# Rows brought back in pieces, a normalisation moved into its consumer, and flag stores moved behind a gather stage, in a four-layer graph network

## The chip, the cores and the metric

One Trainium2 chip; the program runs on one core. The metric is the device time of one execution in microseconds (us). The program has one launch and takes all inputs from the chip's memory (DRAM); the result, 6250 x 256 float32, goes back there.

## What is computed

N = 6250 nodes with D = 256 features, E = 100000 edges sorted by destination. Every layer adds its result to the node rows x:

```python
h = maximum(layernorm(x), 0);  x = x + L0(h)   # attention over 4 heads, gather of two rows for each node
h = maximum(layernorm(x), 0);  x = x + L1(h)   # graph convolution: sum over the edges of (h @ W)[src] * norm
h = maximum(layernorm(x), 0);  x = x + L2(h)   # edge attention, then a feed-forward
h = maximum(layernorm(x), 0);  x = x + L3(h)   # graph attention, 8 heads, and a last layernorm
```

Inside layer 2, after the attention over the edges:

```python
x = h + alpha * (attn.reshape(n, D) @ Wo + bo)          # h: the normalised rows that the layer took in
xn = layernorm(x) * ln2_g + ln2_b
x = x + beta * (gelu(xn @ W1 + b1) @ W2 + b2)
```

Inside layer 3, after the attention: `layernorm(h + attn + bias) * gamma + beta`.

## The kernel before, in words

The nodes are cut into NT = 49 tiles of 128; the rows of a tile lie on the 128 partitions, so that all rows fill one buffer `xr` of 49 x 256 float32 for each partition (6272 KB in all). The program is a list of stages. Each is a block with a program for each engine that it uses; at the end of a block all five engines meet in a barrier. A helper's DMA program runs on SyncE (SP). `load` (L1419) issues its list of DMAs and waits until all have landed. `ticks` (L71) writes a loop over the tiles, unrolled by U, with earlier stages of the same loop delayed by some ticks. `Chain` makes VectorE wait for each of its own instructions.

Five parts matter here.

- `run_flags` (L926) works out, on VectorE, where the runs of equal destinations begin, in a tile `flags` of 104 x 8 x 131 float32. SyncE then stores it eight times, once for each head, to `runs` in DRAM (L960). Those stores are waited for only much later, by `k.s_runs` ahead of layer 1. Next comes the load `ld0` (w0t, w1t and two spread vectors), `fold_attention` (L1812), and the projection of layer 0.
- `layer0_edges` (L825): SyncE loads `l_er`, GpSimd issues two indirect gathers for each tile (L860, L862; 98 in all), and VectorE works on a group of seven tiles when its gathers have landed (L886 to L902).
- The attention over the edges (`attention_edges`) uses the space of `xr` for its own tiles. So `xr` is stored to `x_dram` before it and loaded again after it: in `ld3` for layer 2 and in `ld5` for layer 3.
- After the edges of layer 2: `ld3`, eleven DMAs with the rows first; `fold_gain` (L1456: 32 small matmuls with the weights of W1 as the loaded matrix, then the weights are scaled); `denominators` (L1800, L1802); `normalized` p14 (L510: y = Relu(xr * rs + nb) on ScalarE for 49 tiles); `attention_output` (L1496); `row_stats`; `feed_forward`. In `attention_output` GpSimd adds the bias row to y (L1515), VectorE multiplies the sums by the denominators (L1526), TensorE turns the tile (L1561), ScalarE copies it (L1550), TensorE multiplies by Wo (L1570), VectorE adds to y (L1535) and takes the statistics (L1541).
- After the edges of layer 3: `ld5` (rows, bias3t, gamma3t, beta3t), `denominators`, and `layer3_rows` (L1680): ScalarE normalises (L1691), GpSimd adds the bias row (L1700), VectorE multiplies (L1708), adds (L1717) and takes statistics (L1723).

## Time and profile before

| | |
|---|---|
| time, median of 3 runs | 5262.77 us (5258.1 to 5263.76) |
| profiled execution: time | 5273.07 us |
| profiled execution: span | 5271.2 us |
| mean granted TensorE clock | 0.831 of full speed |
| busy, share of the span | PE 65%, VectorE (DVE) 61%, GpSimd (POOL) 55%, PE weight load 48%, ScalarE (ACT) 45% |

The profile is of one execution; its starts are in us from the start of the span. The time of that execution is 1.9 us above its span. "PEclk" or granted clock is the share of full speed that TensorE was allowed in a stretch. SyncE's rows are the issues of DMAs: their length is the time that the engine stood in the issue, not that of the transfer.

### The profile page before, as it was taken

How to read it: one execution, taken by the hardware profiler on the slowest of the kernel's cores; microseconds unless marked ns; L12 is line 12 of the kernel's file. 1: busy time of each engine (PE TensorE's matmuls, PEld its weight loads, DVE VectorE, ACT ScalarE, POOL GpSimd, SP SyncE). 2: the span in 40 equal slices, each digit the busy share in tenths (PEclk: the TensorE clock that was granted, in tenths of full speed). 3: DMA queues.
4: the chain of work that ended last, by engine and by line, in shares of the span. 5: the costliest groups of instructions: out<-in, count | busy, mean ns of one | idle time of the engine just before them, and what ended most of it. 6: DMA issues, size and time to landing. Idle time of an engine off the chain costs nothing. (4 is left out here: it accounts for less than half of the span.)

```text
span 5271.2 us, 90053 instructions
## 1 busy us (share of the span) xinstructions
PE 3425.7 (65%) x15000; PEld 2519.5 (48%) x15001; DVE 3203.6 (61%) x6949; ACT 2383.5 (45%) x6815; POOL 2877.1 (55%) x2869
## 2 busy tenths in 40 slices
PE   1042666666664677777777777489984777777760
PEld 0031455555553555555555455269973444444430
DVE  6534455555555568888888888372224666666649
ACT  2132555555552325555555555533342555555553
POOL 2134577777773036666666666150006777777736
PEclk9976888989896888888898988699996777777775
DMA  4321566666673256666667766300024444444431
GB/s 131 91 74 52 154 191 194 187 195 195 189 196 110 107 175 203 205 206 206 205 203 207 210 202 199 116 1 0 0 90 129 135 136 136 133 136 135 134 105 49
DMA packets 548134, 754.21 MB, mean 143 GB/s; under 512 B 203411, under 2 KB 421873, under 8 KB 547533
## 3 DMA queue, kind: packets, MB, share of 16 engines
q0 software_dynamic: 154832, 464.50, 31.4%
q1 hardware_dynamic: 393212, 288.80, 17.7%
q14 instruction: 68, 0.55, 0.0%
q8 instruction: 22, 0.36, 0.0%
HBM read 625.45 MB, written 129.11 MB: 143 GB/s over the span
## 5 line engine op out<-in xcount | busy, mean ns | idle before, releaser
L1301 PE MATMUL e_sum<-xr 128*128 128x264 f32 x3328 | 1298.3, 511 | 362.5 <-ACT e_sum L1352 199.0
L1083 POOL DMA_INDIRECT e_got<-t_kv,srct x832 | 898.6, 1080 | 521.4 <-DVE xr L1245 321.1
L1301 PEld LDWEIGHTS e_sum<-xr 128*128 128x128 f32 x3328 | 695.0, 237 | 581.9 <-issue 485.5
L1083 POOL DMA_INDIRECT e_got<-t_xp,srct x832 | 826.3, 993 | 259.0 <-issue 248.1
L1394 ACT ACTIVATE acc<-e_sum x1664 | 646.2, 388 | 709.0 <-PE e_sum L1301 628.4
L678 POOL DMA_INDIRECT l_got<-t,srct x832 | 826.5, 993 | 253.6 <-issue 186.0
L763 PE MATMUL l_sum<-l_got,l_sel 128*128 128x256 f32 x1664 | 582.0, 457 | 364.0 <-DMA l_got<-t,srct 334.3
L1322 PE MATMUL e_pq<-acc,xr 128*128 x1664 | 538.6, 456 | 83.3 <-DVE xr L1271 56.8
L811 ACT ACTIVATE acc<-l_sum x832 | 318.7, 383 | 535.4 <-PE l_sum L763 416.9
L763 PEld LDWEIGHTS l_sum<-l_got,l_sel 128*128 128x128 f32 x1664 | 307.4, 218 | 445.1 <-issue 429.0
L1245 DVE TENSOR_TENSOR xr<-e_got,e_ex 128x1056 f32<-128x1056 f32 x416 | 517.4, 1244 | 0.0
L1322 PEld LDWEIGHTS e_pq<-acc,xr 128*128 128x128 f32 x1664 | 373.0, 230 | 203.0 <-issue 134.1
L1258 DVE TENSOR_TENSOR xr<-e_got,xr 128x1024 f32<-128x1024 f32 x208 | 252.8, 1216 | 148.6 <-DMA e_got<-t_kv,srct 148.4
L1352 ACT ACTIVATE e_sum<-xr 128x264 f32 (+1 forms) x836 | 328.5, 393 | 15.2 <-POOL xr L1079 15.2
L1352 ACT ACTIVATE e_sum<-e_zeros 128x264 f32 (+1 forms) x836 | 327.0, 391 | 7.1 <-POOL e_zeros L1079 7.0
L797 ACT ACTIVATE l_sum<-l_zeros 128x256 f32 (+1 forms) x836 | 319.9, 383 | 11.5 <-POOL l_zeros L674 11.4
L1271 DVE TENSOR_TENSOR xr<-xr,e_pq 128x512 f32<-128x512 f32 x416 | 278.3, 677 | 23.9 <-PE e_pq L1322 18.0
L598 PE MATMUL p_pj_t<-ident,p_pj_z 128*128 128x128 f32 x392 | 82.7, 296 | 297.7 <-ACT p_pj_z L571 296.7
L731 DVE CAST l_turned<-l_pr 128x512 bf16<-128x512 f32 x208 | 143.8, 691 | 194.2 <-PE l_pr L781 176.5
L1276 DVE TENSOR_REDUCE xr<-xr 128x32 f32<-128x1024 f32 x208 | 251.3, 1208 | 0.2
L1079 POOL MEMSET e_zeros<- 128x264 f32 x1 | 0.3, 318 | 435.0 <-POOLq L1978 435.0
L585 DVE COPY p_pj_zt<-p_pj_t 128x256 f32<-128x256 f32 x196 | 83.2, 425 | 213.0 <-PE p_pj_t L598 212.7
(303 smaller groups left out, 5737.4 us busy)
## 6 DMA issues: line engine op xcount, KB each, us to landing
e_selt<-one_hot_rows SPq DMA_DIRECT2D x416, 128.0 KB, 4.0
l_ef<-in_edge_attr_dram SPq DMA_DIRECT2D x832, 32.0 KB
one_hot_rows<-l_turned SPq DMA_DIRECT2D x208, 128.0 KB
one_hot_columns<-l_selb SPq DMA_DIRECT2D x208, 128.0 KB
e_selb<-one_hot_columns SPq DMA_DIRECT2D x208, 128.0 KB, 3.8
l_got<-t,srct POOLq DMA_INDIRECT x832
layer_edge_part<-l_ep SPq DMA_DIRECT2D x52, 256.0 KB
xr<-layer_edge_part SPq DMA_DIRECT2D x52, 256.0 KB, 2.8
```

The source lines that it names most:

```text
L678: pool.indirect_dma_start(got[:, t % R, :], None, table, bass.IndirectOffsetOnAxis(k.src[:, t:t + 1], 0)).then_inc(s_got[t % R // 2], 16)
L763: nc.tensor.matmul(banks[:, ds(at[0][u % IN_PE], D)], sel[:, u % 8, :], got[:, u % R, :], start=False, stop=True, skip_group_check=True).t ...
L797: clear = lambda at: nc.scalar.activation(banks[:, at], zeros[:, :], ACT.Copy).then_inc(s_clear, 1)
L811: nc.scalar.activation(k.acc[:, ds(slot, D)], banks[:, ds(last, D)], ACT.Copy).then_inc(s_acc, 1)
L1083: pool.indirect_dma_start(got[:, t % U, :], None, table, bass.IndirectOffsetOnAxis(k.src[:, t:t + 1], 0)).then_inc(s_got[t % U // 4], 16)
L1245: nc.vector.tensor_tensor(wgt[:, slot % RING:slot % RING + 4, :].rearrange("p s (h c) -> p s h c", h=H), got[:, slot:slot + 4, first:].rea ...
L1258: nc.vector.tensor_tensor(prod[:, slot % 8:slot % 8 + 4, :].rearrange("p s (h c) -> p s h c", h=H), got[:, slot:slot + 4, 0:D].rearrange(" ...
L1271: nc.vector.tensor_tensor(two, two, pq[:, m * 512:m * 512 + 2 * D], ALU.mult).then_inc(s_mul, 1)
L1301: nc.tensor.matmul(banks[:, ds(own_bank[0][a % IN_PE], AW)], sel[:, a % RING, :], wgt[:, a % RING, :], start=False, stop=True, skip_group_ ...
L1322: last = nc.tensor.matmul(pq[:, 2 * n * D // 2:2 * n * D // 2 + D], one_hot, k.acc[:, ds(tile + AW, D)], start=True, stop=True)
L1352: clear = lambda at: nc.scalar.activation(banks[:, at], zeros[:, :], ACT.Copy).then_inc(s_clear, 1)
L1394: nc.scalar.activation(k.acc[:, ds(slot, AW)], banks[:, ds(last, AW)], ACT.Copy).then_inc(s_acc, 1)
```

## The change

Three edits.

1. The eight stores of the flags leave `run_flags` and are issued by SyncE in `layer0_edges`, behind its two small loads. The tile with the flags was already kept until after layer 1's projection.
2. `ld3` and `ld5` give way to `bring_back`: SyncE issues the rows as five DMAs (12, 12, 12, 12 and 1 tiles), each with a semaphore of its own, and then the rest of the list, and the block ends without a wait for any landing. The users wait: ScalarE for a piece of rows ahead of tiles 0, 12, 24, 36 and 48; in layer 2 VectorE and TensorE for wot, bot and alpha (s_w 48) at their start; in layer 3 GpSimd for the three spread vectors at its start. ScalarE's loops in both stages are written out for all 49 tiles.
3. In layer 2 the stage `normalized` p14 is gone; ScalarE's program in `attention_output` does a tile's Relu ahead of its wait for the turned tile, and GpSimd's add waits for it (s_norm). `fold_gain` moves behind `attention_output`, with a block of its own ahead of it in which SyncE waits for the seven other loads (s_ff). alpha is issued third after the rows instead of second to last.

```diff
 # layer0_edges, SyncE
                 for n, a in enumerate((src, dst)):
                     sp.dma_start(er[:, n, :], a[0:NPAD].rearrange("(t p) -> t p", p=P)).then_inc(s_ld, 16)
+                for h in range(H):
+                    sp.dma_start(k.runs.ap().rearrange("(r s h) n -> r s h n", s=CF, h=H)[:, :, h, :],
+                                 k.flags[:, :, :]).then_inc(k.s_runs, 16)
 # run_flags, SyncE
-                sp.wait_ge(s_v, 10)
-                for h in range(H):
-                    sp.dma_start(k.runs.ap().rearrange("(r s h) n -> r s h n", s=S, h=H)[:, :, h, :],
-                                 flags[:, :, :]).then_inc(k.s_runs, 16)
+def bring_back(nc, k, xr, s_rows, pairs, s_pairs):
+    with nc.Block() as block:
+        @block.sync
+        def _(sp):
+            for n, s in enumerate(s_rows):
+                cs = slice(n * BACK * D, min(NT, (n + 1) * BACK) * D)
+                sp.dma_start(xr[:, cs], k.x_dram.ap()[:, cs]).then_inc(s, 16)
+            for (tile, source), s in zip(pairs, s_pairs):
+                sp.dma_start(tile, source).then_inc(s, 16)
 # attention_output, GpSimd
                     t = it * U + u
+                    pool.wait_ge(s_norm, t + 1)
                     nc.gpsimd.tensor_tensor(y[:, ds(t * D, D)], y[:, ds(t * D, D)], bo, ALU.add).then_inc(s_bias, 1)
 # attention_output, VectorE and TensorE
+                dve.wait_ge(s_w, 48)
+                pe.wait_ge(s_w, 48)
 # attention_output, ScalarE
                     t = it * U + u
+                    if t % BACK == 0:
+                        act.wait_ge(s_rows[t // BACK], 16)
+                    nc.scalar.activation(y[:, t * D:(t + 1) * D], xr[:, t * D:(t + 1) * D], ACT.Relu,
+                                         bias=k.nb_x[:, t:t + 1], scale=k.rs_x[:, t:t + 1]).then_inc(s_norm, 1)
                     act.wait_ge(s_t, t + 1)
                     wait(act, s_o, t - 1)
                     nc.scalar.activation(at[:, u % 2, :], pt[u % 2][:, 0:D], ACT.Copy).then_inc(s_at, 1)
-                ticks(act, NT, U, 0, body)
+                for t in range(NT):
+                    body(t // U, t % U)
 # layer3_rows: ScalarE the same wait for a piece and the same written-out loop; GpSimd
+                pool.wait_ge(s_w, 48)
 # layer 2, the list of stages
-            load(nc, "ld3", [(xrv, k.x_dram.ap()), (wot[:, :, :], rows_of(wo)), (bot[:, :], spread(bo)), (wf1t[:, :, :], rows_of(wf1)),
-                             (bf1t[:, :], column(bf1)), (wf2t[:, :, :], rows_of(wf2, FT)), (bf2t[:, :], spread(bf2)),
-                             (gain[:, :], column(ln2_g)), (shift[:, :], column(ln2_b)), (al_[:, :], spread(alpha)),
-                             (be_[:, :], spread(beta))])
+            bring_back(nc, k, xrv, s_rows,
+                       [(wot[:, :, :], rows_of(wo)), (bot[:, :], spread(bo)), (al_[:, :], spread(alpha)),
+                        (wf1t[:, :, :], rows_of(wf1)), (bf1t[:, :], column(bf1)), (wf2t[:, :, :], rows_of(wf2, FT)),
+                        (bf2t[:, :], spread(bf2)), (gain[:, :], column(ln2_g)), (shift[:, :], column(ln2_b)),
+                        (be_[:, :], spread(beta))], [s_out] * 3 + [s_ff] * 7)
+            denominators(nc, "p12", k, rd[:, :])
+            attention_output(nc, k, xrv, y[:, :], wot, bot[:, :], al_[:, 0:1], rd[:, :], s_rows, s_out)
+            with nc.Block() as block:
+                @block.sync
+                def _(sp):
+                    sp.wait_ge(s_ff, 16 * 7)
             fold_gain(nc, k, "fgf", wf1t, FF, gain, shift, bf1t[:, :], True)
-            denominators(nc, "p12", k, rd[:, :])
-            normalized(nc, "p14", k, xrv, y[:, :], ACT.Relu, k.rs_x, k.nb_x, False)
-            attention_output(nc, k, y[:, :], wot, bot[:, :], al_[:, 0:1], rd[:, :])
             row_stats(nc, "p15", k, None)
 # layer 3
-            load(nc, "ld5", [(xrv, k.x_dram.ap()), (b3[:, :], spread(bias3)), (g3[:, :], spread(gamma3)), (be3[:, :], spread(beta3))])
+            bring_back(nc, k, xrv, s_rows, [(b3[:, :], spread(bias3)), (g3[:, :], spread(gamma3)),
+                                            (be3[:, :], spread(beta3))], [s_out] * 3)
             denominators(nc, "p20", k, rd[:, :])
-            layer3_rows(nc, k, xrv, y[:, :], rd[:, :], b3[:, :])
+            layer3_rows(nc, k, xrv, y[:, :], rd[:, :], b3[:, :], s_rows, s_out)
```

## Rows read from the trace of the kernel before

**Rows 1.** The page, first part: busy us of each engine, share of the span, instructions.

```profile
PE 3425.7 (65%) x15000; PEld 2519.5 (48%) x15001; DVE 3203.6 (61%) x6949; ACT 2383.5 (45%) x6815; POOL 2877.1 (55%) x2869
```

**Rows 2.** Timeline, run flags and `ld0`: start us, us, engine, line, operation.

```profile
204.59 16.26 SPq L960 DMA_DIRECT2D runs<-rf_f  x8
221.59 2.37 SPq L1425 DMA_DIRECT2D w0t<-in_L_gnn_weight_dram  x1
...
232.76 0.43 DVE L1812 TENSOR_TENSOR tmp<-w0t,att 128x256 f32<-128x256 f32 x1 [28.20 <-PEq L1421]
```

**Rows 3.** Timeline, layer 2 from `ld3` to attention_output.

```profile
3362.34 0.33 SPq L1425 DMA_DIRECT2D xr<-rows_kept  x1
...
3365.32 15.70 SPq L1425 DMA_DIRECT2D wf2t<-in_L_gnn_W_dram  x1
...
3387.27 0.43 SPq L1425 DMA_DIRECT2D beta_<-in_L_gnn_beta_dram  x1
3390.71 6.90 PEld L1470 LDWEIGHTS fgfp<-shift,wf1t 128*128 128x128 f32 x32 [31.08 <-issue]
...
3400.00 0.52 DVE L1800 TENSOR_SCALAR rd<-acc 128x392 f32<-128x392 f32 x1 [0.53 <-PEq L1464]
...
3403.67 24.17 ACT L510 ACTIVATE y<-xr,nb_x,rs_x 128x256 f32<-128x256 f32 x49 [42.89 <-PEq L1795]
3428.31 0.35 DVE L1520 TENSOR_SCALAR bot<-bot,alpha_ 128x256 f32<-128x256 f32 x1 [25.15 <-PEq L505]
```

**Rows 4.** Timeline, layer 3 from `ld5` to the first update.

```profile
5111.18 0.33 SPq L1425 DMA_DIRECT2D xr<-rows_kept  x1
...
5112.50 1.04 SPq L1425 DMA_DIRECT2D beta3t<-in_L_gnn_beta_dram  x1
...
5135.31 2.57 POOL L1700 TENSOR_TENSOR y<-y,bias3t 128x256 f32<-128x256 f32 x3 [72.49 <-ACT y L1691]
5136.44 0.86 DVE L1717 TENSOR_TENSOR y<-y,l_a 128x256 f32<-128x256 f32 x1 [0.69 <-POOL y L1700]
```

**Rows 5.** Waits of SyncE, 5111 to 5135: us in total, times, longest.

```profile
SPq L1421 <- DMA beta3t<-in_L_gnn_beta_dram: 17.0, 1, 17.0
```

**Rows 6.** Stretches: length, busy us of each engine, granted clock, DMA share, GB/s.

```profile
204.60:221.60 17.00, 0.00 (x0) 0.00 (x0) 0.00 (x0) 0.00 (x0) 0.00 (x0) 1.00 0.86 151
...
335.00:360.00 25.00, 0.00 (x0) 0.00 (x0) 10.95 (x17) 0.23 (x1) 19.52 (x19) 0.50 0.17 46
...
3391.00:3400.00 9.00, 6.70 (x32) 6.61 (x31) 1.67 (x3) 0.00 (x0) 0.00 (x0) 0.50 0.00 0
...
3504.00:3505.00 1.00, 0.00 (x0) 0.00 (x0) 1.00 (x17) 0.33 (x1) 0.00 (x0) 1.00 0.03 8
```

**Rows 7.** Timeline, the load `ld4` of layer 3 and its first user.

```profile
3875.22 0.38 SPq L1425 DMA_DIRECT2D w3p<-in_L_gnn_W_dram  x1
...
3880.05 0.42 DVE L1812 TENSOR_TENSOR tmp<-w3p,att 128x256 f32<-128x256 f32 x1 [6.21 <-PEq L1421]
```

**Rows 8.** Groups by line: 325:490; 3428:3466; 3467:3500 (two). Busy us, mean ns | idle before.

```profile
L886 DVE TENSOR_TENSOR l_lg<-l_al,acc 128x28 f32<-128x28 f32 x7 | 1.3, 188 | 73.5 <-DMA acc<-t,l_ei 73.5
...
L1526 DVE TENSOR_TENSOR ao_a<-acc,rd 128x256 f32 (+1 forms) x24 | 19.7, 828 | 0.0
...
L1526 DVE TENSOR_TENSOR ao_a<-acc,rd 128x256 f32 (+1 forms) x24 | 9.9, 411 | 0.0
L1550 ACT ACTIVATE ao_at<-ao_t 128x256 f32<-128x256 f32 x25 | 9.6, 383 | 24.4 <-PE ao_t L1561 24.4
```

**Rows 9.** DMA issues: count, KB each, median us to landing, in 185:600 and 3361:3400.

```profile
runs<-rf_f SPq DMA_DIRECT2D x8, 425.8 KB
...
xr<-rows_kept SPq DMA_DIRECT2D x1, 6272.0 KB, 17.6
```

**Rows 10.** Timeline, end of attention_output and start of the feed-forward.

```profile
3503.04 1.28 ACT L500 ACT_TABLE_LOAD   x1 [2.75 <-PEq L1508]
...
3514.95 3.65 PEld L1673 LDWEIGHTS ff_h<-ff_zt,wf1t 128*128 128x128 f32 x32
```

More of the change, by code:

```diff
@@ L48 @@
 EPS = 1e-5
+BACK = 12
 BIG = 1e30
@@ L931, in run_flags @@
     with ExitStack() as c:
-        flags = keep.enter_context(nc.sbuf_tensor("rf_f", [R, S, RW], F32))
+        k.flags = flags = keep.enter_context(nc.sbuf_tensor("rf_f", [R, S, RW], F32))
         keys = [c.enter_context(nc.sbuf_tensor(f"rf_k{n}", [R, S, P], F32)) for n in range(3)]
@@ L1493, in _, with attention_output @@
                     v(nc.vector.tensor_scalar(w[:, n, :], w[:, n, :], gain[:, n:n + 1], None, ALU.mult))
-def attention_output(nc, k, y, wo, bo, alpha, rd):
+def attention_output(nc, k, xr, y, wo, bo, alpha, rd, s_rows, s_w):
     U = 4
@@ L1505, in attention_output @@
         po = [c.enter_context(nc.psum_tensor(f"ao_o{n}", [P, 512], F32)) for n in range(2)]
-        s_row, s_bias = sem("ao_srow"), sem("ao_sbias")
+        s_row, s_bias, s_norm = sem("ao_srow"), sem("ao_sbias"), sem("ao_snorm")
         s_a, s_t, s_at, s_o, s_y = sem("ao_sa"), sem("ao_st"), sem("ao_sat"), sem("ao_so"), sem("ao_sy")
@@ L1677, in _, with layer3_rows @@
                 ticks(pe, NT, U, 3, body, 2)
-def layer3_rows(nc, k, xr, y, rd, bias):
+def layer3_rows(nc, k, xr, y, rd, bias, s_rows, s_w):
     U = 7
@@ L1690, in body @@
                     t = it * U + u
+                    if t % BACK == 0:
+                        act.wait_ge(s_rows[t // BACK], 16)
                     nc.scalar.activation(y[:, ds(t * D, D)], xr[:, ds(t * D, D)], ACT.Relu, bias=k.nb[:, ds(t, 1)],
                                          scale=k.rs[:, ds(t, 1)]).then_inc(s_n, 1)
-                ticks(act, NT, U, 0, body)
+                for t in range(NT):
+                    body(t // U, t % U)
             @block.gpsimd
             def _(pool):
+                pool.wait_ge(s_w, 48)
                 def body(it, u):
@@ L1933, in gnn_kernel @@
             rd = sb("rd2", [P, NT * H])
-            load(nc, "ld3", [(xrv, k.x_dram.ap()), (wot[:, :, :], rows_of(wo)), (bot[:, :], spread(bo)), (wf1t[:, :, :], rows_of(wf1)),
-                             (bf1t[:, :], column(bf1)), (wf2t[:, :, :], rows_of(wf2, FT)), (bf2t[:, :], spread(bf2)),
-                             (gain[:, :], column(ln2_g)), (shift[:, :], column(ln2_b)), (al_[:, :], spread(alpha)),
-                             (be_[:, :], spread(beta))])
+            s_rows = [s.enter_context(nc.semaphore(f"rows2_{n}")) for n in range(-(-NT // BACK))]
+            s_out, s_ff = s.enter_context(nc.semaphore("w_out")), s.enter_context(nc.semaphore("w_ff"))
+            bring_back(nc, k, xrv, s_rows,
[9 more added lines that the diff above has]
+                    sp.wait_ge(s_ff, 16 * 7)
             fold_gain(nc, k, "fgf", wf1t, FF, gain, shift, bf1t[:, :], True)
-            denominators(nc, "p12", k, rd[:, :])
-            normalized(nc, "p14", k, xrv, y[:, :], ACT.Relu, k.rs_x, k.nb_x, False)
-            attention_output(nc, k, y[:, :], wot, bot[:, :], al_[:, 0:1], rd[:, :])
             row_stats(nc, "p15", k, None)
@@ L1987, in gnn_kernel @@
             rd = sb("rd3", [P, NT * H])
-            load(nc, "ld5", [(xrv, k.x_dram.ap()), (b3[:, :], spread(bias3)), (g3[:, :], spread(gamma3)), (be3[:, :], spread(beta3))])
+            s_rows = [s.enter_context(nc.semaphore(f"rows3_{n}")) for n in range(-(-NT // BACK))]
+            s_out = s.enter_context(nc.semaphore("w_rows"))
+            bring_back(nc, k, xrv, s_rows, [(b3[:, :], spread(bias3)), (g3[:, :], spread(gamma3)),
+                                            (be3[:, :], spread(beta3))], [s_out] * 3)
             denominators(nc, "p20", k, rd[:, :])
-            layer3_rows(nc, k, xrv, y[:, :], rd[:, :], b3[:, :])
+            layer3_rows(nc, k, xrv, y[:, :], rd[:, :], b3[:, :], s_rows, s_out)
             row_stats(nc, "p23", k, None)
```

## The prediction

> **What bounds the kernel now.** I read the page first, then the timeline at the three places that the change touches, then the DMA and wait views of the same stretches. The page [rows 1] shows no engine above 65% of the span: the program is a chain of stages, closed one after another by a barrier of all engines, and what a stage is worth is its own length. So the question is how long each touched stage lasts and which wait ends last in it.
>
> Three stretches are nearly empty of compute. In the first [rows 2] VectorE ends the run flags at 204.6 us, then SyncE issues eight stores for 16.26 us, the barrier lets the next weight load start at 221.59, and its first user runs at 232.76. In the second [rows 3] the rows come back from 3362.34; SyncE stands 15.70 us in the issue of wf2t, and TensorE starts fold_gain at 3390.71; then ScalarE normalises 49 tiles for 24.17 us alone. In the third [rows 4] rows and three spread vectors take from 5111.18 to 5130.5: SyncE's last issue ends at 5113.54 and it waits 17.0 us more [rows 5].
>
> **Part 1, the flag stores.** They leave the path between VectorE's last flag and the next load. The load's first issue goes from 221.59 to about 205.2 (204.56 plus the 0.7 us between the end of the issues at 220.85 and 221.59): 16.4 us. The load itself now takes 232.76 - 221.59 = 11.2 us, behind stores still in transit: the DMA share is 0.86 while they are issued [rows 6]. A like load of one matrix and two vectors takes 3880.05 - 3875.22 = 4.8 us [rows 7]; with w1t's issue and data more, 5.6 us. That gives 5.6 us. Part 1: 22.0 us. Bounds of the second term: 0 if the 11.2 us were the load's own, 6.4 if it took the 4.8.
>
> In their new place the stores are queued on SyncE behind the two small loads of layer 0 and before nothing: the wait for s_runs comes after the stage. They meet GpSimd's 98 gathers. There the DMA share is 0.17 (25 us from 335) [rows 6], GpSimd issues without pause and sets the pace, and VectorE waits 73.5 us in all, 7 times, for the rows of a group, 9 us in each of the later six [rows 8]. Stores and gathers together ask for 0.86 + 0.17, about one, for some 27 us of a stage of 140; late rows of the first groups eat those 9 us. So I cost it at 0. Without that cover the upper bound is the stores' whole transfer in the way of the gathers: 3.49 MB (8 x 425.8 KB) [rows 9] at 151 GB/s [rows 6], 23 us. The row shows gathers alone at a low share. The Trainium skill (DMA: Bandwidth & Descriptors, Issuing engines are not separate DMA queues) says that DMAs of all issuers run on the same 16 engines and interleave; by it the stores cost the gathers something, up to all of the bound just given, by the rows nothing that reaches the last group; rival (b) has the price.
>
> **Part 2, layer 2.** bring_back waits for no landing, but its block ends only when SyncE has issued everything. The stall in wf2t ends at 3381.02, when the rows (17.6 us to landing) are in [rows 3, 9]; the bytes are the same, so the stalls move in the list and end when they ended. The last issue ended at 3387.70; one short issue fewer stands at the end (alpha moved ahead), so 3387.2, and with a barrier of 0.6 the denominators start at 3387.8 to 3388.1. fold_gain no longer stands before them. From the denominators to the next block it is 3403.67 - 3400.00 = 3.7 us. attention_output thus starts at 3391.8, and its rows and, next in the queue, its weights are there (3380 to 3383). Now the Relu pass is gone as a stage (3403.67 to 3428.31). attention_output takes 3428.31 to 3503.04, 74.7 us [rows 10]; then a barrier for s_ff (0.5), fold_gain, and the statistics.
>
> fold_gain took 3390.71 to 3400.00, 9.3 us, its 32 matrix loads 6.90 us at a granted clock of 0.50, which is 1.2 GHz, with TensorE idle for 31 us before [rows 3, 6]. After attention_output the clock is still 1.00 (2.4 GHz) at 3504 to 3505, with no TensorE work in that stretch [rows 6]. 32 loads of the same shape in the feed-forward take 3.65 us [rows 10]. So fold_gain is 6.0 us. Chain: 3391.8 + 74.7 + 0.5 + 6.0 = 3473.0 against 3503.04 before: 30.0 us.
>
> Inside attention_output ScalarE gets 49 Relus (24.17/49 = 0.49 us) more. They are issued before the wait for the transposes, where it now idles 24.4 us in 25 tiles, 0.98 us each [rows 8], so they lie in idle time. GpSimd's add for tile t now waits for the Relu of t, and VectorE's update of t comes two ticks later. The cost that I can't take at nothing is VectorE's multiply L1526: 828 ns on average while GpSimd adds without pause, 411 ns once it is done [rows 8]. Now the 49 adds are spread over all tiles instead of the first half. 24 tiles pass in the 38 us from 3428, 24 in the 33 us from 3467, 1.58 and 1.37 us each; 48 at 1.37 are 65.8, at 1.58 75.8, now 71.0. An add, in the first stretch one per 0.77 us (31.68 us for 41 in the timeline), fills half a period, so at worst it meets about every second multiply or meets each a little. I take 1.46, near the middle: 70.2, a gain of 0.8; bounds -5.2 and +4.8. The Trainium skill (SBUF — State Buffer, Who interferes with whom) says that a VectorE op with two SBUF inputs and a GpSimd op fully block each other, the later waiting for the earlier to finish. What a full block at every tile would make of it is a rival below. Part 2: 30.8 us.
>
> **Part 3, layer 3.** The block ends after eight issues, near 5115.6, the denominators end at 5119.3, and ScalarE can start: the rows need some 18 us [rows 9], a piece of 12 tiles a quarter of that, 4.5 us, and 12 Relus take 5.9. But bias3t, gamma3t and beta3t stand behind the rows in the same queue. They now land after the rows, the last at 5130.5 [rows 4, 5]; so GpSimd, which waits for all three, can't start before that. VectorE does three multiplies ahead and then waits for GpSimd's first add. First update L1717: 5130.5 + 1.2 (5136.44 less 5135.31, and the wait's end) = 5131.7 against 5136.44 [rows 4]. From there the pace is the old one (VectorE never idle). Part 3: 4.8 us, not the 15 that an early start seems to promise. Bounds 4 and 15.
>
> **Sum.** 22.0 + 30.8 + 4.8 = 57.6 us. The profiled execution has a span of 5271.2 and a time of 5273.07, so about 5215.5 for its like; it is 10 us above the median of the runs, 5262.77. From the median: 5205 us. 0.2% (10.5 us) is about what a measurement of this kernel can tell from no change.
>
> **Rivals.**
> (a) Bias not behind the rows. If the small loads land early, layer 3 saves 15 rather than 4.8, and if SyncE isn't held in the shorter queue of layer 2 either, the start there is bound by wot (about 3383) and not by 3391.8: up to 8 more. 5263 - 57.6 - 10 to 18: 5187 to 5195. Against it: the stall that ends with the rows, and the 17.0 us [rows 3, 5]. 10%.
> (b) The stores hold up the gathers, up to 23 us: 5228. For it: shares that add to one. Against: 9 us of slack in every group. 7%.
> (c) The lock. If every multiply waited for a whole add of 0.77 us, the period would be 1.37 + 0.77 = 2.14, 48 of them 102.7, 31.7 above now: 5263 - 57.6 + 0.8 + 31.7 = 5238. Against it: with adds without pause the multiply is only 0.42 longer, and the period 0.21 [rows 8]. The rule for a full block is the skill's page named in part 2; the rows bear it out only in part. 5%.
> (d) Slower than before: Relu and Copy now alternate on ScalarE. If each change of function reloaded a table (1.28 us, [rows 10]), 98 loads would be 125.8 us in the loop; its period would be 0.38 + 0.49 + 2.57 = 3.44, 48 of them 165, 94 above now, which turns 57.6 into -36: 5299. The point from which it decides: a period above 1.48 + 57.6/48 = 2.68. Against it: in project Relu and Copy alternate in the timeline, and the next load after that Relu pass and the 49 Copies is the one at 3503.04, for the square root [rows 10]. 2%.
> (e) Nothing moves: the stall and the barrier give back the time, for instance the issue of 640 instead of 128 pieces of rows is slower by the 20 us of part 2. No row speaks for it. 2%.
> The forecast itself: 74%, with its own range 5197 to 5213 (the bounds of the pace, -5 to +5, of fold_gain, 0 to 3.3 less, and of the load, 0.8 more or 5.6 less).
>
> **Range.** 5190 to 5222: it takes in most of (a) and the lower half of (b), and leaves out about 2 in 10. Faster 0.96, same 0.02 (e), slower 0.02 (d).
>
> **What the profile after would show.** w0t's first issue near 205.3 and L1812 5.6 us later; last gather as far from the stage's start as before. In layer 2 wf2t or its neighbour still with an issue of over 10 us, the denominators at the same distance (25 to 26 us) from the first piece; no ACT stage of 24 us; L1526 at about 0.6 us on average; fold_gain's 32 loads in under 4 us at a clock of 1.00. In layer 3 ScalarE's Relus some 8 us after the first piece, GpSimd's first add still 19.4 us after it with a wait for beta3t. Wrong would be: a long wait on the row pieces (transfer of pieces slower than the whole), gathers that take longer than before, a period of attention_output above 1.58, or adds that start with the Relus in layer 3.

## The result, and the profile after

The changed kernel takes 5200.05 us, the median of four runs (5191.56 to 5204.38), against 5262.48 us (5258.1 to 5263.76) before: a ratio of 0.9881 with the interval 0.9864 to 0.9898, which is 62.4 us less, between 54 and 72. The forecast was 57.6 us less.

The profiled execution after has a span of 5189.7 us (time 5191.56). The two spans differ by 81.5 us, more than the medians: the profiled execution of before is 10.6 us above its median, that of after 8.5 us below. I cut both spans into stages at the same instructions. The touched stages are 59.8 us shorter. The other 21.7 us are spread over stages in which no instruction was changed (layer 1, 1210.4 against 1203.9 us; layers 2 and 3 up to the moment that the rows come back, 17.6 us less together; fold_attention and the projection of layer 0, 2.4 us more). Executions of one kernel differ by 6 to 35 us here (the table of the experiments), and one stretch without an edit, from layer 0's last group to the return of the rows in layer 2, lasts 2874 to 2898 us in the thirteen traces (2890 before, 2874 after); so I read the touched stages alone.

| stage | before | after | gained | forecast |
|---|---|---|---|---|
| span's start to `ld0`'s first user (L1812, now L1838): first issue, load | 232.76 | 211.23 | 15.7 + 5.9 | 16.4 + 5.6 |
| layer 0's edges, first load to the statistics | 158.55 | 158.37 | 0.2 | 0 |
| first row issue to attention_output (before: with fold_gain and Relu pass) | 65.97 | 28.42 | 37.6 | 36.5 |
| attention_output to the last statistics | 74.47 | 70.43 | 4.0 | 0.8 |
| from there to the feed-forward (after: with fold_gain) | 5.40 | 14.18 | -8.8 | -6.5 |
| layer 3: first row issue to the aggregation | 91.46 | 86.16 | 5.3 | 4.8 |
| sum | | | 59.8 | 57.6 |

The first line of the page after, against [rows 1]: the shares rise a little, since the span is shorter and the work the same.

```profile
PE 3399.8 (66%) x15000; PEld 2492.8 (48%) x15001; DVE 3195.0 (62%) x6949; ACT 2379.4 (46%) x6815; POOL 2863.1 (55%) x2869
```

**Flags.** The timeline of after where [rows 2] were: nothing stands between the last reduction (it ends at 205.44) and `ld0`, and the load takes 5.3 us to its user.

```profile
205.92 0.41 SPq L1425 DMA_DIRECT2D w0t<-in_L_gnn_weight_dram  x1
...
211.23 0.42 DVE L1838 TENSOR_TENSOR tmp<-w0t,att 128x256 f32<-128x256 f32 x1 [5.79 <-PEq L1421]
```

SyncE's timeline in layer 0, after: the eight stores, behind the two small loads of which the first is issued at 306.78.

```profile
307.50 19.02 SPq L851 DMA_DIRECT2D runs<-rf_f  x8
```

VectorE's first instruction of the first, the second and the last of the seven groups, after; the bracket is the time that it idled before, and whose end it waited for.

```profile
332.94 0.19 DVE L890 TENSOR_TENSOR l_lg<-l_al,acc 128x28 f32<-128x28 f32 x1 [23.07 <-DMA acc<-t,l_ei]
...
349.82 0.19 DVE L890 TENSOR_TENSOR l_lg<-l_al,acc 128x28 f32<-128x28 f32 x1 [5.28 <-DMA acc<-t,l_ei]
...
452.89 0.19 DVE L890 TENSOR_TENSOR l_lg<-l_al,acc 128x28 f32<-128x28 f32 x1 [9.00 <-DMA acc<-t,l_ei]
```

The first group's rows come 3.7 us late (23.07 where it is 19.3 with the stores elsewhere, in the experiments below), the second group waits 3.7 us less, and from the third on the wait is 9.0 to 9.1 us. The total is 73.4 us against 73.5 [rows 8]. The stretches after, as in [rows 6]: while the stores run the DMA share is 0.84, and then it falls back.

```profile
306.00:328.00 22.00, 0.45 (x2) 0.29 (x2) 0.54 (x2) 1.28 (x1) 13.54 (x15) 0.50 0.84 165
328.00:360.00 32.00, 0.00 (x0) 0.00 (x0) 20.47 (x30) 0.45 (x2) 25.73 (x21) 0.50 0.28 69
```

**Layer 2.** The timeline after, against [rows 3].

```profile
3326.90 2.46 SPq L1436 DMA_DIRECT2D xr<-rows_kept  x5
...
3332.42 6.37 SPq L1438 DMA_DIRECT2D bf1t<-in_L_gnn_b_dram  x1
3338.83 5.82 SPq L1438 DMA_DIRECT2D wf2t<-in_L_gnn_W_dram  x1
3344.70 4.99 SPq L1438 DMA_DIRECT2D bf2t<-in_L_gnn_b_dram  x1
...
3350.72 0.47 SPq L1438 DMA_DIRECT2D beta_<-in_L_gnn_beta_dram  x1
3351.63 0.52 DVE L1826 TENSOR_SCALAR rd<-acc 128x392 f32<-128x392 f32 x1 [36.67 <-PEq L1431]
...
3355.29 0.60 ACT L1564 ACTIVATE y<-xr,nb_x,rs_x 128x256 f32<-128x256 f32 x1 [29.96 <-PEq L1821]
3355.32 0.35 DVE L1534 TENSOR_SCALAR bot<-bot,alpha_ 128x256 f32<-128x256 f32 x1 [0.53 <-PEq L1821]
```

Before, SyncE stood 15.70 us in wf2t and another 4.67 us in bf2t, the issue behind it; now it stands in three issues for 5 to 6.4 us each. The last issue still ends 24.3 us after the first (25.4 before), so the denominators start 24.7 us after the first piece is issued, though a piece of 12 tiles has landed 9.4 us (median) after its issue. The groups of attention_output after, against [rows 8]: count, busy us and mean ns, idle time before.

```profile
L1528 POOL TENSOR_TENSOR y<-y,bot 128x256 f32 (+1 forms) x49 | 35.8, 731 | 100.5 <-ACT y L1564 100.5
...
L1564 ACT ACTIVATE y<-xr,nb_x,rs_x 128x256 f32<-128x256 f32 x49 | 28.9, 590 | 30.0 <-PEq L1821 30.0
...
L1540 DVE TENSOR_TENSOR ao_a<-acc,rd 128x256 f32 (+1 forms) x49 | 20.1, 413 | 0.5 <-PE ao_t L1582 0.5
...
L1568 ACT ACTIVATE ao_at<-ao_t 128x256 f32<-128x256 f32 x49 | 18.8, 383 | 25.3 <-PE ao_t L1582 25.3
```

VectorE's multiply takes 413 ns on average (406 to 427), although GpSimd now has adds to do up to the last tile. ScalarE has 49 Relus more and still idles 25.3 us before the Copies. A multiply from the timeline of after, and the two adds about it:

```profile
3392.23 0.41 DVE L1540 TENSOR_TENSOR ao_a<-acc,rd 128x256 f32 x1
```

```profile
3391.56 0.72 POOL L1528 TENSOR_TENSOR y<-y,bot 128x256 f32 x1 [0.87 <-ACT y L1564]
3392.64 0.73 POOL L1528 TENSOR_TENSOR y<-y,bot 128x256 f32 x1 [0.36 <-ACT y L1564]
```

The first add is over 0.05 us after the multiply's start, and the second begins at its end; the two engines hardly meet. The timeline and the stretches (granted clock third from the end) of the new end of the stage, against [rows 3, 6, 10]:

```profile
3425.01 0.74 DVE L1555 BATCH_NORM_STATS2 bn_st<-y 128x6 f32<-128x256 f32 x2
3426.41 6.04 PEld L1482 LDWEIGHTS fgfp<-shift,wf1t 128*128 128x128 f32 x32 [2.24 <-issue]
```

```profile
3426.00:3427.00 1.00, 0.56 (x6) 0.59 (x6) 0.00 (x0) 0.00 (x0) 0.00 (x0) 1.00 0.00 0
3427.00:3428.00 1.00, 1.00 (x9) 1.00 (x8) 0.00 (x0) 0.00 (x0) 0.00 (x0) 0.69 0.09 16
3428.00:3429.00 1.00, 1.00 (x7) 1.00 (x6) 0.00 (x0) 0.00 (x0) 0.00 (x0) 0.50 0.00 0
```

TensorE starts fold_gain at 2.4 GHz, but about 1 us later (the mean of the second stretch is 0.69) the clock goes to 1.2 GHz, and most of the 32 loads run at that.

**Layer 3.** The timeline after, against [rows 4].

```profile
5035.01 2.44 SPq L1436 DMA_DIRECT2D xr<-rows_kept  x5
...
5043.09 14.36 ACT L1714 ACTIVATE y<-xr,nb,rs 128x256 f32<-128x256 f32 x29 [8.51 <-PEq L1821]
...
5054.18 3.13 POOL L1726 TENSOR_TENSOR y<-y,bias3t 128x256 f32<-128x256 f32 x4 [67.50 <-DMA beta3t<-in_L_gnn_beta_dram]
5055.01 0.85 DVE L1743 TENSOR_TENSOR y<-y,l_a 128x256 f32<-128x256 f32 x1 [10.80 <-POOL y L1726]
```

ScalarE starts 8.1 us after the first piece is issued, but GpSimd's first add waits for beta3t until 19.2 us after it, as forecast. The DMA issues of that stretch (KB each, us to landing) show the order: the four large pieces first, and the small vector, issued 3.5 us after the first piece, 15.6 us after its own issue; the fifth piece, issued just ahead of the vectors, takes 16.0 us.

```profile
xr<-rows_kept SPq DMA_DIRECT2D x4, 1536.0 KB, 7.9
...
beta3t<-in_L_gnn_beta_dram SPq DMA_DIRECT2D x1, 128.0 KB, 15.6
```

### The profile page after: what moved, and what is told of

Its sections match the earlier page's. It is cut to its first block and busy times, and to the rows that moved or that the text cites. A ratio compares the mean times of both kernels' runs of the same rounds, so it can differ in the third digit from the quotient of the medians.

```text
span 5189.7 us, 89845 instructions
## 1 busy us (share of the span) xinstructions
PE 3399.8 (66%) x15000; PEld 2492.8 (48%) x15001; DVE 3195.0 (62%) x6949; ACT 2379.4 (46%) x6815; POOL 2863.1 (55%) x2869
## 5 line engine op out<-in xcount | busy, mean ns | idle before, releaser
L1322 PE MATMUL e_pq<-acc,xr 128*128 x1664 | 521.3, 445 | 112.7 <-DVE xr L1271 80.8
```

What stands on the lines that cost most here:

```text
L1322: last = nc.tensor.matmul(pq[:, 2 * n * D // 2:2 * n * D // 2 + D], one_hot, k.acc[:, ds(tile + AW, D)], start=True, stop=True)
```

## The experiments

Eleven kernels ran, the edits being against the changed kernel except where it is said. Kernels of one group ran on the same chip with their own runs of before. "Layer 2" is from the first issue of the list behind the edges to the first instruction of the feed-forward, "layer 3" from the first issue to the aggregation, both in the profiled execution (145.84 and 91.46 us before). Two executions of one program differ in layer 2 by up to some 3 us (e6 and e9 below).

| kernel | median (lowest to highest), us | before | ratio, interval | layer 2 | layer 3 |
|---|---|---|---|---|---|
| changed kernel | 5200.05 (5191.56 to 5204.38) | 5262.48 | 0.9881 (0.9864 to 0.9898) | 113.03 | 86.16 |
| e1_flags_back | 5235.30 (5216.45 to 5245.71) | 5272.73 | 0.9924 (0.9902 to 0.9947) | 110.73 | 86.12 |
| e2_flags_late | 5211.76 (5198.20 to 5221.50) | 5272.73 | 0.9895 (0.9875 to 0.9915) | 110.76 | 86.26 |
| e3_one_piece | 5207.74 (5201.89 to 5213.47) | 5272.73 | 0.9877 (0.9860 to 0.9895) | 113.94 | 86.25 |
| e10_relu_apart | 5230.14 (5226.53 to 5236.75) | 5272.73 | 0.9927 (0.9910 to 0.9945) | 140.84 | 86.03 |
| e4_bias_first | 5186.57 (5185.36 to 5200.62) | 5264.34 | 0.9856 (0.9832 to 0.9881) | 110.84 | 78.30 |
| e5_ff_loads_later | 5190.74 (5180.65 to 5200.81) | 5264.34 | 0.9863 (0.9842 to 0.9885) | 102.79 | 86.25 |
| e6_weights_first | 5178.88 (5175.14 to 5185.80) | 5264.34 | 0.9836 (0.9814 to 0.9857) | 94.38 | 86.32 |
| e9_combined | 5171.22 (5167.20 to 5180.32) | 5264.34 | 0.9821 (0.9799 to 0.9844) | 91.33 | 78.62 |
| e7_adds_after_copy | 5273.33 (5266.10 to 5289.77) | 5270.16 | 1.0007 (0.9995 to 1.0018) | 148.14 | 91.25 |
| e8_adds_after_multiply | 5266.55 (5251.87 to 5287.34) | 5270.16 | 0.9997 (0.9980 to 1.0014) | 142.07 | 91.39 |
| e11_warm_fold | 5205.06 (5195.46 to 5211.51) | 5270.16 | 0.9877 (0.9858 to 0.9897) | 114.69 | 86.25 |

**e1_flags_back: part 1 undone.**

```diff
 # run_flags, SyncE
+                sp.wait_ge(s_v, 10)
+                for h in range(H):
+                    sp.dma_start(... runs ..., flags ...).then_inc(k.s_runs, 16)
 # layer0_edges, SyncE
-                for h in range(H):
-                    sp.dma_start(... runs ..., flags ...).then_inc(k.s_runs, 16)
```

> The changed kernel with only the flag stores undone: they stand in run_flags again. Theory: the stores cost their issue (16 us) and the queue behind them (the load ld0 takes 11.2 us instead of 5.3), so this kernel is 21.6 us slower than the changed one, about 5222 against 5200, and layer 0 from its first load to the statistics keeps its 158.4 us. Rival (the stores paid for part of it in layer 0): layer 0 becomes shorter than 158.4 and the loss is less than 21.

The ratio is 0.0043 above that of the changed kernel, 22.6 us of 5263, where 21.6 were expected and 22.0 forecast for part 1. Both ratios have an interval, so that the 22.6 us are known to some 15 us only; in the traces VectorE idles 31.30 us ahead of `ld0`'s first user in e1, 28.20 before and 5.79 after, which is 25.5 and 22.4 us. Layer 0 takes 158.7 us in e1, as expected. SyncE's timeline of e1 and VectorE's first user:

```profile
206.57 17.86 SPq L961 DMA_DIRECT2D runs<-rf_f  x8
225.17 3.06 SPq L1426 DMA_DIRECT2D w0t<-in_L_gnn_weight_dram  x1
```

```profile
237.84 0.42 DVE L1839 TENSOR_TENSOR tmp<-w0t,att 128x256 f32<-128x256 f32 x1 [31.30 <-PEq L1422]
```

The issues of `ld0` are themselves held behind the stores (3.06 us for w0t against 0.41), and the load takes 12.7 us against 5.3. So the second term, 5.6 us, comes from the stores ahead of the load and is not the load's own.

**e2_flags_late: the stores where nothing covers them**, behind VectorE's sixth group.

```diff
 # layer0_edges, SyncE
+                sp.wait_ge(s_lg, 6)
                 for h in range(H):
                     sp.dma_start(... runs ..., flags ...).then_inc(k.s_runs, 16)
```

> The changed kernel with the stores issued in layer 0 only after the sixth of its seven groups of gathers has reached VectorE, so that they travel beside the last group, which has no slack behind it. Theory (the stores are free in layer 0 because VectorE waits 9 us in every group, not because the gathers don't feel them): the last group lands later, by some us up to 9 and more, and the wait for s_runs after the stage shows too; the stage grows from 158.4 by 3 to 15 us. Rival (gathers don't feel the stores at all): the last group's rows come as before, and only what of the 23 us of transfer is left after the stage is waited for.

The groups of e2, the first, the second and the last (the four between wait 9.0 to 9.1 us):

```profile
329.61 0.19 DVE L891 TENSOR_TENSOR l_lg<-l_al,acc 128x28 f32<-128x28 f32 x1 [19.33 <-DMA acc<-t,l_ei]
...
350.22 0.19 DVE L891 TENSOR_TENSOR l_lg<-l_al,acc 128x28 f32<-128x28 f32 x1 [9.00 <-DMA acc<-t,l_ei]
...
459.02 0.19 DVE L891 TENSOR_TENSOR l_lg<-l_al,acc 128x28 f32<-128x28 f32 x1 [14.62 <-DMA acc<-t,l_ei]
```

Without later groups behind them the stores cost 14.62 - 9.0 = 5.6 us; the stage is 164.2 us long instead of 158.4, inside the 3 to 15 us expected. The wait for s_runs that was expected to show as well does not: from the last group to layer 2's rows it is 2876 us, in the usual range. The bound of 23 us was far too high: the same stores delay the gathers by 3.7 us early and 5.6 us late, so the two share the engines and do not queue one behind the other. In the changed kernel's place the later groups take the 3.7 us back. The Trainium skill (DMA: Bandwidth & Descriptors, Issuing engines are not separate DMA queues) has the DMAs of all issuers interleave on the same engines; these runs agree, with 3.7 and 5.6 us as the price. Between the times of e2 and the changed kernel the intervals overlap, so the 5.6 us are shown by the trace alone.

**e3_one_piece: the rows as one DMA.** `BACK = 12` becomes `BACK = 49`; all else of the change stays.

> The changed kernel with the rows in one DMA again in both layers (piece size 49 tiles), all waits as in the changed kernel. Theory: the number of pieces buys nothing here, since layer 2 starts when SyncE has issued its list (28 us after the first issue) and layer 3's first add waits for beta3t, both later than the last row. So 5200 within 5 us; in layer 3 first add 19.2 us after the first issue, layer 2 first Relu 28 to 29.5 us after it. Rival (pieces matter): first Relu or first add 5 us or more later, 5210 and up.

The ratio is 0.9877, that of the changed kernel within its interval, and the stages agree to 1 us, as expected. SyncE's timeline of e3:

```profile
3351.83 15.02 SPq L1438 DMA_DIRECT2D wf2t<-in_L_gnn_W_dram  x1
```

The long stall is in one issue again (with 4.80 us in bf2t behind it), and the last issue ends 24.9 us after the first. The five pieces bring nothing in this kernel: what starts the users is the end of SyncE's list in layer 2 and beta3t in layer 3 (ScalarE starts 18.2 us after the issue instead of 8.1, GpSimd at 19.2 in both).

**e10_relu_apart: the Relu pass as a stage of its own again.**

```diff
 # attention_output
-                    pool.wait_ge(s_norm, t + 1)
-                    if t % BACK == 0:
-                        act.wait_ge(s_rows[t // BACK], 16)
-                    nc.scalar.activation(y[...], xr[...], ACT.Relu, ...).then_inc(s_norm, 1)
 # list of stages, layer 2, ahead of attention_output
+            (a block in which ScalarE waits for the five pieces)
+            normalized(nc, "p14", k, xrv, y[:, :], ACT.Relu, k.rs_x, k.nb_x, False)
```

> The changed kernel with layer 2's Relu pass as a stage of its own again, behind the denominators and a wait for all five pieces; the adds of GpSimd in attention_output run freely as before the change. Theory: the pass costs 24.6 us with its barrier, the wait block 0.6, and attention_output goes back from 70.4 to 74.5 us, since the adds meet VectorE's multiplies again: 29 us slower than the changed kernel, about 5229. Rival (the merge is worth only its pass): 25 us slower, attention_output stays at 70.4.

The ratio is 0.0046 above the changed kernel's, 24 us; layer 2 is 27.8 us longer, where 29 were expected. Of these 25.2 lie ahead of the first multiply, and 3.4 in the stage itself: its 48 periods take 69.72 us and not 66.36 (what follows is 0.8 shorter). The group of multiplies of e10 while GpSimd adds (the stage of Relus takes 24.17 us, as before):

```profile
L1539 DVE TENSOR_TENSOR ao_a<-acc,rd 128x256 f32 (+1 forms) x14 | 11.1, 803 | 0.0
```

So fusing the Relu brings two things: its 24 us leave the path, and the adds come one for each tile, at a moment that the Relu sets.

**e8_adds_after_multiply and e7_adds_after_copy: the kernel before, with the adds paced in two phases.** Which is it, the number of adds beside a multiply or the moment? Nothing else of the change is in these two.

```diff
 # before, attention_output, GpSimd: e8; in e7 the wait is for s_at
                     t = it * U + u
+                    pool.wait_ge(s_a, t + 1)
                     nc.gpsimd.tensor_tensor(y[...], y[...], bo, ALU.add).then_inc(s_bias, 1)
```

> As e7_adds_after_copy, but the add of tile t waits for VectorE's multiply of tile t (s_a), so that it begins where the multiply ends, as it does in the changed kernel. Theory: no multiply waits, mean 0.41 us as with GpSimd idle, attention_output 70.4 us as in the changed kernel, 4 us less than before, from one wait. Rival (the changed kernel's 70.4 come from something else, the Relus on ScalarE or the weights): attention_output stays at 74.5.

> The kernel before with one more wait: in attention_output GpSimd adds the bias to tile t only after ScalarE's copy of tile t (s_at), so that the adds are spread over all tiles, as in the changed kernel, but begin about 0.3 us ahead of the next multiply of VectorE. Theory (it is the moment at which an add starts, not how many run per tile, that costs): the multiply waits for the add that runs, mean 0.6 to 0.85 us for all 49 tiles, attention_output 74 to 79 us instead of 74.5. Rival (spreading the adds alone is enough): multiply at 0.41 us, attention_output 70 to 71 us.

In both the adds come one for each tile. Timeline of e8, a multiply of VectorE (L1527) and the two adds of GpSimd about it:

```profile
3441.36 0.42 DVE L1527 TENSOR_TENSOR ao_a<-acc,rd 128x256 f32 x1
```

```profile
3440.59 0.73 POOL L1516 TENSOR_TENSOR y<-y,bot 128x256 f32 x1 [0.61 <-DVE ao_a L1527]
3441.98 0.73 POOL L1516 TENSOR_TENSOR y<-y,bot 128x256 f32 x1 [0.66 <-DVE ao_a L1527]
```

Each add starts 0.2 us after a multiply's end, and this one has all but ended when the next begins; from about the fifteenth tile on every second add reaches 0.15 to 0.2 us into the next multiply, which then takes 0.43 or 0.48 us. The same of e7:

```profile
3441.56 0.41 DVE L1527 TENSOR_TENSOR ao_a<-acc,rd 128x256 f32 x1
...
3446.05 0.94 DVE L1527 TENSOR_TENSOR ao_a<-acc,rd 128x256 f32 x1
```

```profile
3441.71 0.84 POOL L1516 TENSOR_TENSOR y<-y,bot 128x256 f32<-128x256 f32 x1 [1.41 <-ACT ao_at L1551]
...
3445.99 0.72 POOL L1516 TENSOR_TENSOR y<-y,bot 128x256 f32 x1 [0.36 <-ACT ao_at L1551]
```

In the first pair the add starts inside the multiply and is the one that grows, from 0.73 to 0.84 us (the one at 3443.42 to 0.98). In the second pair the multiply comes 0.06 us after the add and grows from 0.41 to 0.94. The mean multiply is 429 ns in e8 and 537 in e7 (below the 600 to 850 expected there, since in e7 it is often the multiply that is first), the period from tile to tile 1.38 us (66.2/48) and 1.50 (71.97/48), against 1.47 before and 1.38 after; attention_output takes 70.3 and 76.6 us, where 70.4 and 74 to 79 were expected, and layer 2 is 142.07 and 148.14 us against 145.84 before. By the time of the whole kernel neither is told from before. So it is the moment that counts: with the same number of adds e8 has the pace of after and e7 is slower than before.

The size can be read off the same rows. The multiply at 3446.05 starts when 0.66 us of the add are left, and grows by 0.53; the add at 3441.71 starts when 0.26 us of the multiply are left, and grows by 0.11; in e8 0.20 us of an add are left, and the multiply grows by 0.07. Over the traces of before, e7, e8 and e10, wherever one such instruction meets one other, the second takes longer by what is left of the first less 0.13 to 0.14 us, and by nothing where less than that is left. So the second waits for the first to end, and what it costs is the rest of the first, not the whole of it. The Trainium skill (SBUF — State Buffer, Who interferes with whom) says that GpSimd and a VectorE instruction with two inputs in SBUF use one shared pair of ports under a lock, and that the order of issue decides who is blocked; the traces agree, and show both orders: the multiply at 0.77 to 0.95 us under the unpaced adds of before, the add at up to 0.98 and 1.02 us in e7.

**e11_warm_fold: TensorE kept at work up to fold_gain.** Twelve matmuls of 128x256 that nobody reads, behind the last one of attention_output.

```diff
 # attention_output, TensorE
                 ticks(pe, NT, U, 1, body)
+                pe.wait_ge(s_at, NT)
+                for n in range(12):
+                    last = nc.tensor.matmul(pt[0][:, 0:D], k.ident[:, :], wo[:, 0, :], start=True, stop=True)
```

> The changed kernel with 12 further matmuls of 128x256 at the end of TensorE's program in attention_output (their result is not used), which fill the time until VectorE's last statistics. Theory (fold_gain took 6.04 us and not 3.65 because the granted clock fell to 0.5 about 1 us after its start, after TensorE had been idle for 1.9 us): with the idle time cut the clock stays at 1.00 through fold_gain and its 32 loads take 3.7 us. Rival (the clock looks at what the matmuls of fold_gain themselves do, one column each, and falls in any case): the loads take 5 us or more again.

Timeline and stretches of e11:

```profile
3438.87 3.65 PEld L1482 LDWEIGHTS fgfp<-shift,wf1t 128*128 128x128 f32 x32 [1.05 <-issue]
```

```profile
3425.00:3438.00 13.00, 12.10 (x59) 9.66 (x58) 7.56 (x21) 4.11 (x10) 3.69 (x6) 1.00 0.00 0
...
3441.00:3443.00 2.00, 1.60 (x15) 1.51 (x14) 0.33 (x2) 0.00 (x0) 0.00 (x0) 0.90 0.00 0
```

The weight loads are idle for 1.05 us ahead of fold_gain's instead of 2.24, and the 32 loads take 3.65 us, the forecast's number. From the first load to the aggregation it is 6.2 us against 8.6. But the extra matmuls outlast VectorE's last statistics, and fold_gain starts 4.1 us later; layer 2 is 1.7 us longer and the time the same.

Does this show that work ahead of the loads holds the clock? The clock falls in e11 too: the mean of 0.90 over its last stretch is a fall to 0.50 at about 3442.6, and the last load ended at 3442.52. In the nine traces with an unchanged fold_gain, the changed kernel's among them, TensorE ends its last matmul 1.83 us ahead of the loads every time, and yet they take between 4.16 (e1) and 6.42 us (e3), as the clock falls late or early. The stretch of the fall in e1 and in e3:

```profile
3479.00:3480.00 1.00, 1.00 (x9) 1.00 (x8) 0.00 (x0) 0.00 (x0) 0.00 (x0) 0.73 0.00 0
```

```profile
3448.00:3449.00 1.00, 0.67 (x6) 0.70 (x6) 0.00 (x0) 0.00 (x0) 0.00 (x0) 0.93 0.00 0
```

From the first load (3476.42 in e1, 3448.30 in e3) that is 3.0 and 0.6 us, and 3.7 us in e11. But from the end of the last matmul before the loads it is 4.9 and 2.4 us, and 4.4 us in e11, between the two. So one execution of e11 shows what the loads take at 2.4 GHz, and not that the twelve matmuls keep the clock there: a fall that comes at no fixed moment after the last matmuls, with the loads merely starting sooner behind them, fits as well. That stays open.

**e4, e5, e6, e9: is it the order of SyncE's list?** e4 puts the three vectors of layer 3 ahead of the rows. e5 takes the seven loads of the feed-forward out of `bring_back` and issues them inside attention_output. e6 does e5 and puts wot, bot and alpha ahead of the rows. e9 is e6 with e4.

```diff
 def bring_back(..., small_first=False):          # e4: True in layer 3; e6: in layer 2; e9: in both
+            if small_first:
+                small()
             for n, s in enumerate(s_rows):
                 ...
+            if not small_first:
+                small()
 # attention_output: e5, e6, e9
+            @block.sync
+            def _(sp):
+                for tile, source in later:       # wf1t, bf1t, wf2t, bf2t, gain, shift, beta_
+                    sp.dma_start(tile, source).then_inc(s_ff, 16)
```

> The changed kernel with layer 3's three spread vectors issued ahead of the five pieces of rows. Theory (the vectors stand behind 6.4 MB in one queue, and that sets GpSimd's first add at 19.2 us after the first issue): they now land within some 5 us, the first add follows ScalarE's first Relu, about 9.5 us after the first issue, and layer 3's rows end 9 to 10 us earlier: ratio to the kernel before 0.986 where the changed kernel has 0.988. Rival (pace of VectorE or of the pieces gives it back): first add early, but the stage's end, 86.0 us after its first issue, moves by less than 5.

> The changed kernel with layer 2's seven feed-forward loads issued by SyncE inside attention_output instead of in the block that brings the rows back; rows still ahead of wot, bot and alpha. Theory (what holds the start is that the block ends only when SyncE has issued all of its list, 17 us of which it stands in bf1t, wf2t and bf2t): the block ends about 4.5 us after the first issue, the denominators at 8.5, and TensorE and VectorE wait for wot, bot and alpha, behind the rows, until about 17: attention_output's first multiply 17 to 18 us after the first issue instead of 28.7, 11 us gained. Rival (the transfers bound it): first multiply still later than 25 us.

> As e5_ff_loads_later, with wot, bot and alpha issued ahead of the rows. Theory: now attention_output starts as soon as the denominators are done, about 8.5 us after the first issue, since the first piece lands by then, and pieces come every 4 us where 12 tiles take 17: 20 us gained over the changed kernel, 9 over e5. Here the pieces matter for the first time. Rival (the rows arrive too slowly, or the feed-forward loads beside attention_output hold them up): ScalarE waits for a piece for more than 3 us, and less than 15 is gained.

> e4_bias_first and e6_weights_first together. Theory: the two gains add, 29 us below the changed kernel, ratio 0.9825 to the kernel before. Rival (they overlap with something else): less than 20 us below it.

Timeline of e4 in layer 3:

```profile
5049.39 3.06 ACT L1720 ACTIVATE y<-xr,nb,rs 128x256 f32<-128x256 f32 x6 [10.95 <-DMA xr<-rows_kept]
5050.15 2.28 POOL L1732 TENSOR_TENSOR y<-y,bias3t 128x256 f32<-128x256 f32 x3 [59.11 <-ACT y L1720]
```

GpSimd adds 0.8 us after the first Relu, 11.3 us after the first issue (9.5 were expected), and layer 3 is 7.9 us shorter (9 to 10 expected). The cause named in the forecast, the vector behind the rows, is the right one. Now ScalarE waits for the first piece (10.95 us) and starts 9.2 us after its issue, where the rows as one DMA let it start after 18.2 us (e3); so here the pieces should do work, but no run has this order with one piece.

e5 ends the list after 4.0 us, and yet VectorE can start only at 3363.07, 20.6 us after the first piece is issued (the first multiply was expected at 17 to 18); the wait has moved to alpha, which lies behind the rows:

```profile
3363.07 0.35 DVE L1539 TENSOR_SCALAR bot<-bot,alpha_ 128x256 f32<-128x256 f32 x1 [13.00 <-DMA alpha_<-in_L_gnn_alpha_dram]
```

It gains 10.2 us in layer 2. With the weights ahead as well (e6) it is 18.7 us (20 expected), the first multiply comes 9.8 us after the list's first issue, and the first Relu waits for a piece that comes 1.3 us after VectorE's start:

```profile
3338.64 0.35 DVE L1545 TENSOR_SCALAR bot<-bot,alpha_ 128x256 f32<-128x256 f32 x1 [0.53 <-PEq L1832]
...
3339.91 0.60 ACT L1575 ACTIVATE y<-xr,nb_x,rs_x 128x256 f32<-128x256 f32 x1 [12.36 <-DMA xr<-rows_kept]
```

e9 adds the two up: 21.7 us in layer 2 and 7.5 in layer 3, 29.2 together (29 expected); by the ratios it is 0.0060, 31.6 us. Its layer 2 is e6's program, so 3 us of the 21.7 are what two executions differ by. At 0.9821 (0.9799 to 0.9844) it is the fastest version found. By their time alone, e4 and e5 are not told from the changed kernel, since the intervals overlap; only e6 and e9 are clear of it.

## Why the prediction was right, and where a step failed

- **Part 1**: 16.4 + 5.6 forecast, 15.7 + 5.9 in the profiles, 22.6 by e1. VectorE's last flag came 0.9 us later in this execution, which makes most of the 0.7. In layer 0 nothing was lost, and for the reason named: the slack of a group took the delay back (23.07 and 5.28 us). Rival (b) was possible only where no group follows, and there it is 5.6 us and not 23 (e2).
- **Part 2, the start of attention_output**: forecast 29.5 us after the first piece, measured 28.4. The stall in SyncE's queue sets it, whatever the pieces (e3). The picture of one issue of over 10 us was wrong in form: it is 6.37 + 5.82 + 4.99, and that comes from the five pieces, since with one DMA and alpha in the same place it is 15.02 in wf2t again (e3).
- **Part 2, the pace**: the term that was mis-sized. Forecast 0.8 us gained, measured 4.0, inside the bound of 4.8. I had taken half the interference because half a period holds an add. But the Relu that releases an add ends, after the first few tiles, within 0.4 us of a multiply's end, so that the add fills the gap between two multiplies: 413 ns and not 600 (e8 and e7 show that the phase does it, e10 that it comes with the fused Relu). I had also written that the rows bear out a full block only in part; e7 and e8 show a full block, of which a multiply pays only what is left of the add.
- **Part 2, fold_gain**: this step failed. The forecast had it at 6.0 us because the clock stood at 1.00 where the old program had its statistics; measured 8.4 us in the profiled execution, of 9.3 before. A reading of 1.00 at one place said nothing about the next 6 us: in all nine traces of this fold_gain the clock falls to 0.50 within its loads. How early differs, so the size of the miss does too: from the first load to the aggregation it is 8.6 us here and 6.7 to 8.9 in the other eight, against about 6.2 forecast. e11 gets the 3.65 us and pays for them; what makes the clock fall when it does is not shown. The stage's tail cost 8.8 us instead of 6.5.
- **Part 3**: 4.8 forecast, 5.3 measured, with the wait for beta3t as told (15.6 us to landing); e4 takes it away and gains what stood behind it.
- **The rivals**: (a) did not come true in the changed kernel, but e6, e4 and e9 reach what it describes by moving the small loads, and its 10 to 18 us more were too low: 26.5 us in the stages of e6 and e4 together, 29.2 in e9. (c) fell: a multiply waits for what is left of an add, and in the changed kernel next to nothing is left. (d) fell: table loads do not appear in the loop. (e) fell: the distances hold.

The two misses in part 2 go against each other: 3.2 us too little gain from the pace, 2.3 too much from the tail with fold_gain. So the sum of the stages (57.6 forecast, 59.8 measured) came closer than these terms, by luck.

## What to carry to other kernels

A block that waits for no landing still ends only when its engine has issued the whole list, and a small load behind a large one lands after it; so put what the first user needs at the head of a list, and what is for later in a later block, before cutting a transfer into pieces (here the order and the later block gave 29 us, the pieces alone nothing). When two engines disturb each other, look at who starts first and not only at how often they overlap: one wait at the right place gave 4 us. And read the clock over the whole stretch in which the moved work will run, with what TensorE does just ahead of it.

## What the runs showed of the hardware that I had not expected

- A multiply of VectorE with two inputs in SBUF takes 0.41 us alone, 0.77 to 0.95 where unpaced adds of GpSimd are under way; if the multiply is first, the add grows from 0.73 to 0.84 or 0.98. Whichever is second is longer by what is left of the first, less 0.13 to 0.14 us. In the changed kernel's phase next to nothing is left, and neither grows.
- TensorE's clock fell from 1.00 to 0.50 within fold_gain's loads in nine of nine traces, but 0.6 us after the first load in one and 3.0 us in another, with the same work of TensorE ahead; the 32 loads took 4.16 to 6.42 us by that. In e11 it fell 0.1 us behind the last of them (3.65 us).
- Stores of 3.49 MB that keep the DMA share at 0.84 to 0.86 delay indirect gathers by only 3.7 to 5.6 us.
- Where SyncE's stall lies depends on the number of issues ahead of it, when it ends hardly does: 15.70 and 4.67 us in two issues, or 6.37, 5.82 and 4.99 in three, the last of them over about 23 us after the first issue of the list in both.
